# Reordered instruction streams in a fused cross-attention and feed-forward block

**Profile.** How to read it: one execution, slowest core, us unless ns; L and a number is a source line. 1 busy time by engine, 2 the same in 40 slices (tenths; PEclk the granted TensorE clock), 3 DMA queues, 4 the chain that set the end, 5 groups by cost and what they waited for, 6 DMA issues and landing times.

```text
span 449.3 us, 8151 instructions
## 1 busy us (share of the span) xinstructions
PE 433.1 (96%) x2892; PEld 393.4 (88%) x2892; DVE 378.6 (84%) x769; ACT 286.9 (64%) x453; POOL 291.8 (65%) x230
## 2 busy tenths in 40 slices
PE   8999999999979999999999999999999999999995
PEld 7888798889869888898989888998989998998985
DVE  5898878989778979799797979799788877679877
ACT  3682654848475578745977477745976387629373
POOL 3766856554768557894778647895677543783642
PEclk9999999999989999999999999999999999999999
DMA  8840420451234750448215661436313331011002
GB/s 283 282 140 4 134 76 2 140 150 52 93 98 139 199 141 1 140 126 216 93 49 161 187 151 31 142 101 193 96 42 100 104 103 39 1 48 47 3 0 95
DMA packets 43498, 47.23 MB, mean 105 GB/s; under 512 B 8513, under 2 KB 39745, under 8 KB 43457
## 3 DMA queue, kind: packets, MB, share of 16 engines
q1 hardware_dynamic: 42368, 45.13, 33.4%
q10 hardware_dynamic: 1088, 1.57, 1.0%
HBM read 30.76 MB, written 15.93 MB: 104 GB/s over the span
## 4 chain that ended last, share of the span: by engine, by line
POOL 26%; issue 21%; PE 17%; DVE 10%; ACT 2%; DMA 1%; SPq 0%; POOLq 0%; ACTq 0%; DVEq 0%
PE ps L1855 17%; POOL ek_lo L242 4%; POOL ev_lo L242 3%; POOL x_beta L650 3%; DVE hid_lo L1147 3%; POOL emb L354 2%; POOL xk_lo L242 2%; POOL a_rows L650 1%; DVE xk L1070 1%; POOL rs_fin L630 1%; POOL rs_ff L630 1%; POOL nmr_fin L633 1%; POOL rs_mid L630 1%; POOL ve_ff L621 1%; DVE xk L922 1%
## 5 line engine op out<-in xcount | busy, mean ns | idle before, releaser
L1855 PE MATMUL ps<-w_hi,hid_hi 128*128 128x256 f32 x248 | 61.0, 282 | 0.0
L1855 PE MATMUL ps<-w_lo,hid_hi 128*128 128x256 f32 x248 | 60.8, 282 | 0.0
L1630 ACT ACTIVATE hid_hi<-ps,b 128x512 fp32r<-128x512 f32 x60 | 37.7, 680 | 23.1 <-PE ps L1855 23.0
L1855 PE MATMUL ps<-a_hi,w_hi 128*128 128x512 f32 x128 | 50.8, 397 | 0.0
L1855 PE MATMUL ps<-a_hi,w_lo 128*128 128x512 f32 x128 | 50.7, 396 | 0.0
L242 POOL TENSOR_TENSOR ek_lo<-y,ek_hi 128x1024 fp32r<-128x1024 f32 x13 | 36.2, 2782 | 21.3 <-DVE xr L1070 17.5
L1855 PEld LDWEIGHTS ps<-w_hi,hid_hi 128*128 128x128 f32 x248 | 46.7, 188 | 0.6 <-issue 0.2
L1855 PEld LDWEIGHTS ps<-w_lo,hid_hi 128*128 128x128 f32 x248 | 46.7, 188 | 0.3
L1147 DVE SCALAR_TENSOR_TENSOR hid_lo<-ps,neg_b,hid 128x512 fp32r<-128x512 f32 x60 | 41.3, 737 | 3.3 <-ACT hid L1636 3.2
L1636 ACT ACTIVATE hid<-hid_hi,neg_b 128x512 f32<-128x512 f32 x60 | 40.0, 722 | 0.0
L1855 PE MATMUL ps<-w_hi,hid_lo 128*128 128x256 f32 x248 | 36.0, 285 | 1.0 <-DVE hid_lo L1147 0.4
(11 more groups left out here) (287 smaller groups left out, 1414.5 us busy)
## 6 DMA issues: line engine op xcount, KB each, us to landing
x_in<-in_x SPq DMA_DIRECT2D x8, 512.0 KB, 4.7
emb<-in_ctx SPq DMA_DIRECT2D x8, 512.0 KB, 4.0
x_beta<-in_x SPq DMA_DIRECT2D x8, 512.0 KB, 4.4
out<-out_sb SPq DMA_DIRECT2D x7, 512.0 KB, 4.4
key_room<-norm SPq DMA_DIRECT2D x6, 512.0 KB, 2.6
y<-key_room SPq DMA_DIRECT2D x24, 128.0 KB, 2.9
fin_room<-xk SPq DMA_DIRECT2D x6, 512.0 KB, 2.6
out_sb<-fin_room SPq DMA_DIRECT2D x24, 128.0 KB, 2.9
```

The lines of the kernel that those rows point to most:

```text
L1630: act.activation(tile(hi, b, T), bank(relu_pair(n, q), b), ACT.Relu, bias=b1[:, m:m + 1]).then_inc(hid_hi_done, 1)
L1855: return pe.matmul(o, s, m, start=start, stop=stop, skip_group_check=True)
```

**Starting point.**

| what | before |
|---|---|
| median of three runs | 451.1 us |
| profiled execution | 450.98 us, span 449.3 us, granted clock 0.996 |
| TensorE (PE) busy | 433.1 us, 96% |
| VectorE (DVE) busy | 378.6 us, 84% |
| ScalarE (ACT) busy | 286.9 us, 64% |
| GpSimd (POOL) busy | 291.8 us, 65% |
| PE's longest wait, for ACT gate_q (L1490), once, in 124 to 128 us | 2.4 us |
| PE's wait for DVE sums_r (L964), once, in 112 to 116 us | 0.8 us |
| PE's waits from 140 to 400 us | four for DVE res (L874), 1.1 us in all |
| granted clock in 124 to 128 and 128 to 132 us | 0.97, 0.60 |
| head statistics on DVE in step 2 (L828, four tiles) | 1.36 us, at 128.60 us |

**Task.**

```python
emb = layernorm(x) + ctx
q, k, v = emb @ wq + bq, emb @ wk + bk, emb @ wv + bv
w  = pos_bias * (abs(i - j) < 64)
ek = exp(k - max_t(k));  ew = exp(w - max_j(w))
y  = sigmoid(q) * (ew @ (ek * v)) / (ew @ ek)
a  = layernorm(y @ wo + bo + emb) * gamma + beta
h  = layernorm(relu(a @ w1 + b1) @ w2 + b2 + a) * gamma + beta
x1 = x + tanh(g_xattn) * h
n  = layernorm(x1); n_prev is n one row earlier in t
xr, xk = mu_r * n + (1 - mu_r) * n_prev, mu_k * n + (1 - mu_k) * n_prev
out = x1 + tanh(g_ffn) * sigmoid(xr @ W_r.T) * (relu(xk @ W_k.T) ** 2 @ W_v.T)
```

**Change tried.** No instruction is added or dropped. Within the program of each engine some instructions change places: in the first two items (the low part of the hidden tile, ek_high, emb_high and emb_low, the transposes of the third embedding), in step 2 (GpSimd's y_low behind the wait for the xr mix; VectorE's head statistics ahead of the mixes), in every step from 2 on (sums_low from between the two products of the second `inverse` to behind both), and in the tail (the two halves' work on ScalarE, VectorE, GpSimd and TensorE).

```diff
--- before.py
+++ after.py
@@ -756,11 +756,8 @@
                     emb_square_low(pool, d)
                 if has(d):
                     emb_plus_bo(d, 1 - p)
-                if a == 0:
-                    y_low(pool, i)
                 pool.wait_ge(xr_done, DC * (a + 1))
-                if a > 0:
-                    y_low(pool, i)
+                y_low(pool, i)
                 xk_low(pool, a)
                 xr_low(pool, a)
                 if has(e):
@@ -809,14 +806,11 @@
             last_stats("fin", 0)
             last_stats("ff", 1)
             last_stats("fin", 1)
-            def last_xr_low(h):
+            for h in range(2):
                 pool.wait_ge(xr_hi_done, BATCH + h)
                 pool.tensor_tensor(half(xr_lo, h), half(last_xr_t, h), f32(half(xr_hi, h)), ALU.subtract).then_inc(last_xr_lo, 1)
-
-            last_xr_low(0)
             pool.wait_ge(sq_hi_done, BATCH)
             pool.tensor_tensor(half(sq_lo, 0), half(last_xk_t, 0), f32(half(sq_hi, 0)), ALU.subtract).then_inc(sq_lo_done, 1)
-            last_xr_low(1)
 
 
         @block.vector
@@ -977,15 +971,13 @@
                 dve.wait_ge(den_read, DC * n + c + 1)
                 dve.reciprocal(tile(y, c, T), tile(y, c, T)).then_inc(recip_done, 1)
 
-            def inverse(n, c, between=None):
+            def inverse(n, c):
 
                 if c == 0:
                     dve.wait_ge(hid_lo_done, 2 * (NQ * (n - 1) + 1))
                 dve.wait_ge(guess_done, logs(n) + c + 1)
                 dve.scalar_tensor_tensor(out=bank(0, c), in0=bank(1, c), scalar=-2.0, in1=tile(y, c, T),
                                          op0=ALU.mult, op1=ALU.mult).then_inc(den_read, 1)
-                if between is not None:
-                    between()
                 dve.wait_ge(den_read, DC * n + c + 1)
                 dve.scalar_tensor_tensor(out=bank(0, c), in0=bank(0, c), scalar=2.0, in1=tile(y, c, T),
                                          op0=ALU.add, op1=ALU.mult).then_inc(inverse_done, 1)
@@ -1205,9 +1197,9 @@
             head_stats(2)
             hidden_low(0, 0)
             keep_values(1, 3)
-            hidden_low(0, 1)
             keys_low(1)
             weigh_values(1)
+            hidden_low(0, 1)
             dve.wait_ge(dve_const, 2)
             dve.wait_ge(row_const, 3)
 
@@ -1216,8 +1208,8 @@
                 gate_den(i, 0)
                 gate_den(i, 1)
                 recip(i, 0)
+                emb_low(d)
                 sums_low(i, 1)
-                emb_low(d)
                 recip(i, 1)
                 make_y(i)
                 key_max(d)
@@ -1253,11 +1245,13 @@
                 inverse(i, 0)
                 if a == 0:
                     turn_fin_squares(a)
-                inverse(i, 1, lambda: sums_low(i, 1))
+                inverse(i, 1)
+                sums_low(i, 1)
                 gate_inverse(i)
                 make_y(i)
                 if a == 0:
                     key_max(d)
+                    head_stats(e)
                 mix_k(a)
                 mix_r(a)
                 if is_last(i):
@@ -1268,8 +1262,6 @@
                     if has(e):
                         head_stats(e)
                 turn_key_squares(d)
-                if a == 0:
-                    head_stats(e)
                 attention_sum(i, p)
                 hidden_low(b, 2)
                 square(a)
@@ -1424,18 +1416,17 @@
             last_xk_low(0)
             last_mix_r(0)
             last_mix_k(1)
-            last_square(0)
             last_xk_low(1)
             last_mix_r(1)
+            last_square(0)
+            last_square(1)
             gate_ffn(a)
-            last_square(1)
-            last_gate(0)
             dve.wait_ge(sq_hi_done, BATCH + 1)
             dve.tensor_tensor(half(sq_lo, 1), half(last_xk_t, 1), f32(half(sq_hi, 1)), ALU.subtract).then_inc(last_sq_lo, 1)
             make_out(a)
-            last_out(0)
-            last_gate(1)
-            last_out(1)
+            for h in range(2):
+                last_gate(h)
+                last_out(h)
 
 
         @block.scalar
@@ -1688,8 +1679,8 @@
             a_high(0)
             exp_keys(1)
             hidden_high(0, 0)
+            ek_high(1)
             hidden_high(0, 1)
-            ek_high(1)
             normalise("head", 2, x_in)
             sums_high(1, 0)
             ev_high(1)
@@ -1697,8 +1688,8 @@
             def first_step(i, p):
                 b, d, e = i - 1, i + 1, i + 2
                 act.wait_ge(v_done, d)
+                emb_high(d)
                 sums_high(i, 1)
-                emb_high(d)
                 unit_high(6)
                 unit_high(7)
                 y_high(i)
@@ -1836,14 +1827,14 @@
             last_xk_high(0)
             last_prev_r(0)
             last_normalise(1)
+            last_prev_k(1)
             last_xr_high(0)
-            last_prev_k(1)
-            last_relu_k(0)
             last_xk_high(1)
             last_prev_r(1)
+            last_relu_k(0)
+            last_xr_high(1)
+            last_relu_k(1)
             last_square_high(0)
-            last_relu_k(1)
-            last_xr_high(1)
             last_tanh_r(0)
             last_square_high(1)
             last_tanh_r(1)
@@ -2201,17 +2192,15 @@
                 pe.wait_ge(ek_hi_done, i + 1)
                 pe.wait_ge(val_done, i + 1)
                 weigh(i, 0, 1, ek_hi, ek_lo, ek_lo_done, den_done)
-                if i > 1:
+                if i == 1:
+                    turn_emb(d, 1 - p)
+                else:
                     add_hidden(b, 0)
                 relus_read(NQ * b + 2)
                 pe.wait_ge(ev_hi_done, i + 1)
                 pe.wait_ge(sums_lo_done, 2 * i + 1)
-                def ahead_of_low():
-                    add_hidden(b, 1, rest=False)
-                    if i == 1:
-                        turn_emb(d, 1 - p)
-
-                weigh(i, 1, 2, ev_hi, ev_lo, ev_lo_done, num_done, lambda: add_hidden(b, 1, high=False), ahead_of_low)
+                weigh(i, 1, 2, ev_hi, ev_lo, ev_lo_done, num_done, lambda: add_hidden(b, 1, high=False),
+                      lambda: add_hidden(b, 1, rest=False))
                 if is_last(i):
                     last_step_products(i, a, b)
                     return
@@ -2370,8 +2359,8 @@
             ffn_v(a, turn_and_first_keys)
             last_gates(0)
             last_keys(1)
+            last_gates(1)
             last_values(0)
-            last_gates(1)
             last_values(1)
```

**After the run.** Slower: a run takes 1.2% more time than it did.

The kernel after the change takes 456.18 us (four runs, 455.56 to 456.66), against 451.12 us before: ratio 1.0116, 95% interval 1.0100 to 1.0133, so 5.1 us slower (4.5 to 6.0 by the interval). The profiled execution took 455.75 us, with a span of 454.0 us and a mean granted clock of 0.996.

A forecast was written before the change was run, and what follows sets the result against it. The prediction took TensorE, busy 96% of the span, as the bound, so growing waits decide. Its terms, 1.3 + 2.7 + 0.3 + 1.8 = 6.1 us, less some slack, gave 456.6 us, eight in ten between 453.6 and 459.4.

The forecast's parts named there:

- step 2: Attention output's y_lo follows the xr mix, pushed by head statistics and sums; ffn_k starts near 130.0 instead of 127.25: +2.7 us.
- the tail: End of the kernel: xr_high(0) moves behind two copies, 1.4 us later; last_gate(0) stands behind make_out; last output 1.8 us later.
- the steady steps: Later loop steps, [rows 1] and steps 3 to 7: moved subtraction gives TensorE a new sums_r wait of 0.2 to 0.3 us; +1.3 us.
- the prologue: Start through step 1: TensorE waits about 1.2 us for the early-turned embedding; VectorE's chain absorbs most: +0.3 us.
- The low clock: In step 2, a longer idle stretch of TensorE may also hold the clock down longer; no size given.
- The allowance for slack: Over the whole kernel, some slack was to take part of the 6.1 us sum, giving 456.6 us; no place named.

**Why the total was right and its terms were not.**

In what follows, where the starts of one instruction in two traces are compared, the difference in how the two executions began (up to 0.8 us, seen ahead of everything that was moved) is taken off.

The measured time, 456.18 us, lies 0.4 us from the forecast of 456.6, and the direction and the kind of loss, longer waits of an engine that is 96% busy, were as forecast. But no single place has the size that was given to it: three terms were too large and one too small, and in two of them, the steady steps and the prologue, the wait was right and its fate was wrong.

**The main cause.** The 5.1 us come from four separate places in which an instruction that must wait, or that isn't needed yet, was put ahead of one that TensorE needs. Each was measured. With the reordering of the prologue and step 1 alone the kernel is 1.0 us slower (452.41 against 451.38), with the later sums_low alone 0.9 (452.23), with the tail alone 1.1 (452.44). The step 2 part costs 0.7 us alone (452.08) but 1.7 us in the full change: with it taken out, the kernel takes 454.51 us and not 456.18. The first three are 2.9 us together, with 1.7 us for step 2 that is 4.6 of the 5.1 us; the remaining 0.5 is within the uncertainty of the total (4.5 to 6.0). The traces close the sum more tightly: TensorE is 3.26 us late near the end of step 7 after the full change and 1.96 without the step 2 part, which gives 1.3 us to step 2 and 2.0 to the prologue and the later sums, and the tail adds the last 1.3 us, to 4.58. No part is over 2 us. Step 2 is the largest by the times; by the traces it and the tail are alike.

**Steady steps: right wait, wrong sum.** The prediction said that the subtraction for sums_r, with 0.3 us to spare, would come 0.2 to 0.3 us late once it stood behind the second product of the reciprocal's correction, and that all five later steps would keep that: 1.3 us. The wait is there, 0.18 us in step 4. The failed step is the multiplication by five. In steps 3 to 5 the values that VectorE hands to TensorE come every 51.4 us in both kernels. TensorE is late by 0.5 us in the middle of the step, and its 0.3 us wait for the values later is gone. VectorE, which the moved subtraction makes late too, is on time again two instructions further on: the first instruction of its xk mix takes 0.74 to 0.77 us instead of 1.22, and what differs beside it is an addition on GpSimd, which before ends 0.66 us after its start and now 0.22 us. That this overlap is the cause was read from the traces and not isolated. In step 6 VectorE waits for TensorE instead, and TensorE's delay stays; in step 7 nothing runs on GpSimd beside the mix, which takes 0.74 us in both kernels, and the second wait stays too: 0.87 us in all. A busy share of 96% did not mean that every wait of TensorE lengthens the loop.

**Step 2: right chain, wrong worth.** The prediction let the head statistics and the sums push the mixes, y_lo follow the xr mix, and ffn_k (the channel mix's product with xk) start 2.7 us late, all of it kept. The chain is right. ffn_k starts 4.3 us late in the kernel after (132.23 against 127.49, where the prediction put 127.25), of which 1.2 us is the prologue's; 1.0 of the other 3.1 us is the low granted clock over the eight products of y_lo, the low part of the attention's output. The failed step is that all of it is kept: in the full change step 2 costs 1.7 us. With the step 2 part taken out ffn_k starts early and runs at the full clock, but ffn_r behind it on TensorE needs res, the attention sum, and TensorE waits 1.02 us for it at once; a later ffn_k uses that time up. Against that kernel the full change is 3.1 us late at ffn_k, 1.9 behind ffn_r, 1.5 in step 3 (the 0.3 us wait for the values has gone too) and 1.3 at the end. The low clock, which the prediction feared would be longer, moved. The windows of 4 us of the kernel after, from 124 us on (length, busy us of PE, PEld, DVE, ACT and POOL with their instructions, granted clock, DMA share, GB/s):

```profile
124.00:128.00 4.00, 2.48 (x19) 2.19 (x17) 3.83 (x12) 3.02 (x6) 0.05 (x1) 1.00 0.00 0
128.00:132.00 4.00, 1.65 (x7) 1.65 (x8) 1.30 (x2) 4.00 (x7) 4.00 (x2) 0.73 0.00 0
132.00:136.00 4.00, 4.00 (x20) 3.37 (x19) 3.46 (x11) 0.79 (x2) 3.92 (x5) 0.84 0.48 172
```

Before, the clock was 0.60 from 128 to 132, during the long products of ffn_k, which start every 0.43 us there instead of every 0.23. After, it is low from the wait on, over the eight short products of y_lo (2.08 us instead of 1.12) and only the first two or three of ffn_k. So the low clock is paid once before and once after the change, and not at all in the profiled execution without the step 2 part (1.00 from 124 to 132 us), which has the 1.02 us wait in its place. The Trainium skill, "TensorE: Matmul & The Clock Gate", section "What's actually happening", has it that the engine knows two clocks, 1.2 and 2.4 GHz, and that "the default state is throttled, and activity releases the throttle"; the trace agrees, in that products of 512 columns start either 0.43 or 0.23 us apart and the low clock sets in during or right behind an idle stretch of 2.4 or 3.9 us.

**That y_low was the culprit of step 2** was implied by the largest wait, 3.9 us, which names it. That is mostly not so. With y_low alone moved, TensorE waits 3.4 us for y_lo and ffn_k is 1.0 us late, but eight of twelve runs took 451.13 to 451.65 us, as the kernel before (median 451.34). The other four, at a granted clock of 0.992, took 452.36 to 453.28, so that on the mean y_low costs 0.4 us: not by the wait itself, but by making such executions possible, of which the kernel before had none in its 49 runs of these two measurements. With the head statistics ahead of the mixes as well, the eight of eleven runs at 0.995 or more took 451.48 to 452.34, about 0.6 us more than those with y_low alone. So the statistics make most of the usual loss, and they delay the mixes the more, the less VectorE idles ahead of them: by 0.55 us with a gap of 1.14 us, by 1.29 us with a gap of 0.35, which the later sums leave. The statistics alone were not run, so their share is a difference of two kernels. y_low is slow where it stands because it runs on GpSimd: 2.35 us for 1024 columns in float32, where VectorE takes 1.21 for the same subtraction (line 242, at 431.93 us in the kernel before). The Trainium skill, "GPSIMD Engine Reference", section "Elementwise — side-by-side cycle accounting", gives a factor of 1.96 between the two engines' times for an addition of two float32 tensors; the trace agrees, with 1.9.

**Prologue and step 1: the absorption failed.** The prediction had TensorE 1.2 us late there and most of it absorbed by the wait in step 2, leaving 0.3 us, because VectorE's chain sets that wait. TensorE's new waits are 1.6 us, and 1.0 us stays. The failed step is that VectorE's chain was taken to be on time. It hangs on the same products: in step 1 it waits for what TensorE makes late, so with this part moved alone it enters step 2 1.26 us late, TensorE's wait for gate_q (exp_keys) stays at 2.3 us, and nothing is absorbed. The cause of the delay is on ScalarE: the copy that makes ek_high, put ahead of ready work on the hidden tile, holds it up while ScalarE idles 2.47 us.

**Tail: mechanism right, size off.** xr_high(0) behind the two copies was counted as 1.4 us late and the last output as 1.8 us. With the tail alone moved the time grew by 1.1 us. In its trace, counted from the last products ahead of the tail, xr_high(0) is 1.18 us and the last product 1.36 us late (1.15 and 1.32 after the full change). The copies, put first, start 0.1 us earlier than they did behind it, and xr_high(0) starts 0.7 us after they do, though they take 0.8. Of the 1.36 us at the end about 0.65 is that make_out (the output of the item before the last) starts later and 0.7 the product last_gate(0) that now stands behind it; from there on VectorE's last four instructions follow one another with no gap over 0.04 us. The prediction named last_gate(0) and later gates and values, and gave no terms for them.

So the sum of 6.1 us, cut to 5.5 for slack, met 5.1 in part by luck. By the times of the parts the steady steps, step 2 and the tail were counted too large by 0.4, 1.0 and 0.7 us and the prologue too small by 0.7. Net, the sum was about 1.4 us above what the parts measured. The allowance for slack, for which no place was named, took 0.6 us off, and the total holds 0.5 us that no part accounts for, so that the forecast ended 0.4 us high.

**What to carry to other kernels.**

In a kernel of several in-order streams ask of each moved instruction two things: what stands behind it on its own engine, and whether the engine that waits later in the same period for something else would have stood still anyway. A wait added at one point of a loop is only a cost if no later wait of that period shrinks; follow one instruction per step in both traces, here VectorE's values, and see whether it comes later; the largest busy share does not tell. Slack is shared between moves: two moves that use the same gap cost more together than one by one, so measure one part alone and also the whole without it. Look at the single runs too: a move can leave the median as it is and make some executions slower. And the longest wait in a list names the last to arrive, which need not be what makes the end later.

**What the runs showed of the hardware.**

- The same kernel has executions at two levels that go with the granted clock. With y_low alone moved, four of twelve runs had a mean granted clock of 0.992 and took 452.36 to 453.28 us; the other eight, at 0.995 or more, took 451.13 to 451.65. With both moves of step 2, three of eleven at 0.992 took 453.15 to 453.22, the others at most 452.34. The kernel after had two of six at 0.990 and 0.991, with 456.66 and 457.17 us, the others at most 456.22. Neither the kernel before nor that with the later sums alone had a run below 0.995. All three kernels with such executions let TensorE wait 3.4 to 3.9 us for y_lo instead of 2.4 for exp_keys. Within each of the two with parts of the change the two groups lie about 1.3 to 1.5 us apart. One such execution was profiled: its granted clock is 0.50 from 128 to 132 us and 0.80 from 132 to 136, against 0.60 and 1.00 before. What decides between the two was not tried.
- After a wait of 2.4 us in the same step the clock fell to 0.60 of full speed over the next 4 us in the kernel before, but stayed at 1.00 with the prologue moved alone (a wait of 2.3 us) and in the kernel without the step 2 part (1.7 us). The times hardly show it, since at the full clock TensorE then waits 1.0 us for res.
- VectorE's xk mix, an instruction of 128x512 with two inputs in SBUF, took 1.22 us in step 4 of the kernel before (224.51), when GpSimd's addition ended 0.66 us after its start, and 0.77 us with the later sums alone (225.43), when that addition ended 0.22 us after its start. In steps 3, 5 and 6 it was 1.23 and 0.74 to 0.75.
- VectorE's last product of make_out, 128x1024, took 3.23 us at 247.16 in the kernel before and 1.28 us at 443.10. GpSimd is at work beside it in the first case (its own subtraction of 2.40 us takes 3.42 us there) and idle in the second. No run isolates the two.
